# The last batch's weighted sum, projection, addition and output by quarters of its columns

**Trace summary.** The page is one execution under the profiler, slowest core; times in us unless marked ns, Lnnn a source line. Parts: engine busy times, 40 slices in busy tenths (PEclk is TensorE's granted clock), DMA queues, the critical chain, the costliest instruction groups (busy, mean ns, idle before and its releaser), DMA issues.

```text
span 819.4 us, 12497 instructions
## 1 busy us (share of the span) xinstructions
PE 768.2 (94%) x3860; PEld 600.7 (73%) x3860; DVE 641.0 (78%) x1669; ACT 581.5 (71%) x1212; POOL 237.0 (29%) x734
## 2 busy tenths in 40 slices
PE   5999999999999999999979999989998988999996
PEld 4788887766888999888856666556777366888874
DVE  4888876698878888878789999976885666878773
ACT  4445554797766666765789999985775847787872
POOL 5554530000000000004056565345771033333310
PEclk9999999999999999999999999999999999999999
DMA  7600000000000000000000000001000000111011
GB/s 221 166 1 1 1 1 0 1 1 0 1 1 1 1 0 1 1 1 1 0 1 1 2 1 1 1 2 52 0 2 1 0 1 1 31 36 38 29 40 39
DMA packets 21467, 13.92 MB, mean 17 GB/s; under 512 B 749, under 2 KB 19866, under 8 KB 21402
## 3 DMA queue, kind: packets, MB, share of 16 engines
q1 hardware_dynamic: 21402, 13.13, 5.5%
HBM read 8.94 MB, written 4.19 MB: 16 GB/s over the span
## 4 chain that ended last, share of the span: by engine, by line
PE 66%; DVE 15%; ACT 10%; issue 7%; DMA 1%; POOL 1%; SPq 0%; DVEq 0%; ACTq 0%; POOLq 0%
PE bank L300 11%; PE bank L727 11%; PE bank L302 11%; PE bank L301 11%; ACT scratch_f L952 5%; PE bank L822 4%; PE bank L675 3%; PE bank L679 3%; PE bank L676 3%; PE bank L535 3%; PE bank L745 3%; DVE x_stream L1476 2%; DVE scratch_f L1460 2%; DVE scratch_f L1358 1%; DVE scratch_r L1659 1%
## 5 line engine op out<-in xcount | busy, mean ns | idle before, releaser
L952 ACT ACTIVATE scratch_f<-bank,lstm_bias 128x512 f32<-128x512 f32 (+1 forms) x252 | 145.4, 638 | 24.0 <-PE bank L679 16.8
L267 POOL TENSOR_TENSOR ln_diff<-ln_stats 128x4 f32<-128x4 f32 x64 | 16.0, 250 | 436.1 <-DVE ln_stats L256 436.1
L293 ACT ACTIVATE scratch_f<-x_stream,ln_bias,ln_rstd 128x128 f32<-128x128 f32 x256 | 104.7, 483 | 13.5 <-POOL ln_bias L285 13.5
L727 PE MATMUL bank<-scratch_f 128*128 128x512 f32 (+3 forms) x256 | 95.9, 517 | 4.2 <-DVE scratch_f L1460 4.2
L300 PE MATMUL bank<-col_hi,scratch_r 128*128 128x512 f32 (+1 forms) x252 | 93.5, 371 | 4.3 <-ACT scratch_f L952 3.3
L302 PE MATMUL bank<-col_hi,scratch_r 128*128 128x512 f32 (+1 forms) x252 | 92.9, 368 | 0.0
L301 PE MATMUL bank<-col_lo,scratch_r 128*128 128x512 f32 (+1 forms) x252 | 92.8, 368 | 0.0
L300 PE MATMUL bank<-adjT_hi,scratch_r 128*128 128x512 f32 x192 | 79.7, 415 | 3.2 <-DVE col_lo L1312 2.2
L1025 ACT ACTIVATE scratch_f<-scratch_f,soft_bias 128x512 f32<-128x512 f32 (+3 forms) x128 | 80.7, 633 | 0.6 <-DVE soft_bias L1647 0.5
L727 PEld LDWEIGHTS bank<-scratch_f 128*128 128x128 f32 x256 | 46.2, 189 | 44.0 <-issue 37.1
L301 PE MATMUL bank<-adjT_lo,scratch_r 128*128 128x512 f32 x192 | 76.2, 397 | 0.0
(11 more groups left out here) (206 smaller groups left out, 1914.0 us busy)
## 6 DMA issues: line engine op xcount, KB each, us to landing
x_stream<-in_x SPq DMA_DIRECT2D x16, 256.0 KB, 4.9
out_x<-x_stream SPq DMA_DIRECT2D x16, 256.0 KB, 2.3
adj_rows<-in_adj SPq DMA_DIRECT2D x2, 1024.0 KB, 6.3
scratch_f<-in_L_gnn_Whh SPq DMA_DIRECT2D x1, 768.0 KB, 9.4
scratch_f<-in_L_gnn_W SPq DMA_DIRECT2D x2, 128.0 KB, 2.4
scratch_f<-in_L_gnn_Wqkv SPq DMA_DIRECT2D x1, 192.0 KB, 3.0
scratch_f<-in_L_gnn_Wg SPq DMA_DIRECT2D x2, 64.0 KB, 5.9
gat_w<-in_L_gnn_W SPq DMA_DIRECT2D x1, 64.0 KB, 1.7
```

The lines of the kernel that those rows point to most:

```text
L293: i = act.activation(N[:, st.ring(lag, ring), c, :], X[:, bass.ds(b, 1), c, :].rearrange("p o d -> p (o d)"), ACT.Relu, bias=nbias[:, r, c ...
L727: mm = pe.matmul(bank[7][:, t0:T], N[:, r, c, :], PT[:, c, t0:T], start=(c == 0), stop=(c == CH - 1))
L952: i = act.activation(tile_view(TG[:, k, g, :], p), tile_view(bank[4 * k + g], p), ACT.Tanh, bias=lstm_bias[:, p - 1, g:g + 1], scale=1.0 i ...
```

**Timings so far.**

| | us |
|---|---|
| measured, median of 3 (range) | 822.47 (822.43 to 822.75) |
| the profiled execution's own time | 821.12 |
| its span in the trace | 819.4 |
| PE busy | 768.2 (94%) |
| DVE busy | 641.0 (78%) |
| ACT busy | 581.5 (71%) |
| POOL busy | 237.0 (29%) |
| mean granted TensorE clock | 0.992 |

**Reference program.**

```python
qkv = x @ Wqkv
q, k, v = jnp.split(qkv, 3, axis=-1)
scores = jnp.einsum('btd,bsd->bts', q, k) * scale + adj_mask
scores = jnp.where(causal, scores, NEG)
attn = jax.nn.softmax(scores, axis=-1)
y = jnp.einsum('bts,bsd->btd', attn, v)
return y @ Wo            # reference adds this to the stream and returns it
```

**Change tried.** For batch 15 alone, `attend` is replaced by four `last_attend(c)`, one for each 128 columns, in bank c; c takes the c+1 key chunks that reach its columns. Quarters 0 and 1 are queued at the end of the PE step before, 2 and 3 in the batch's own step. ScalarE copies each quarter as its bank is done; four `last_project(c)` write banks 4 to 7; VectorE adds each quarter and SyncE sends each in a transfer of 64 KB, where one of 256 KB stood. The other batches are as before.

```diff
--- before.py
+++ after.py
@@ -467,10 +467,13 @@
             sp.wait_ge(gat["final"], NB)
             sp.dma_start(A[:, :, :], adj.rearrange("(c p) s -> p c s", p=P)).then_inc(in_adj2, 16)
             ov = out.rearrange("b (c p) d -> p b c d", p=P)
-            for b in range(NB):
+            for b in range(NB - 1):
                 sp.wait_ge(att["final"], b + 1)
                 sp.dma_start(ov[:, bass.ds(b, 1), :, :], X[:, bass.ds(b, 1), :, :]).then_inc(out_dma, 16)
-            sp.wait_ge(out_dma, 16 * NB)
+            for c in range(CH):
+                sp.wait_ge(att["final"], NB + c)
+                sp.dma_start(ov[:, NB - 1, c, :], X[:, NB - 1, c, :]).then_inc(out_dma, 16)
+            sp.wait_ge(out_dma, 16 * (NB - 1 + CH))
 
 
         @block.gpsimd
@@ -841,6 +844,12 @@
                     pe.wait_ge(att["qt"], st.b(2) + 1)
                     scores(0)
                     scores(1)
+                if st.has(4) and st.b(4) == NB - 1:
+                    last_attend(2)
+                    last_attend(3)
+                    for c in range(CH):
+                        last_project(c)
+                    return
                 if st.has(4):
                     attend(st, att)
                 if st.has(1):
@@ -858,6 +867,29 @@
                 if st.has(3):
                     probs_t(st, att, 2)
                     probs_t(st, att, 3)
+                if st.has(3) and st.b(3) == NB - 1:
+                    last_attend(0)
+                    last_attend(1)
+
+            def last_attend(c):
+
+                if c == 0:
+                    pe.wait_ge(att["x_new"], NB)
+                    pe.wait_ge(att["nt"], NB)
+                    pe.wait_ge(att["qt"], NB)
+                    pe.wait_ge(att["u"], CH * NB)
+                pe.wait_ge(att["pt_act"] if c % 2 == 0 else att["pt_dve"], 2 * NB - 1 + c // 2)
+                cs = slice(c * P, (c + 1) * P)
+                for k in range(c + 1):
+                    mm = pe.matmul(bank[c][:, 0:P], N[:, (NB - 1) % 4, k, :], PT[:, k, cs], start=(k == 0), stop=(k == c))
+                mm.then_inc(att["ag_mm"], 1)
+
+            def last_project(c):
+                pe.wait_ge(att["ag"], NB + c)
+                cs = slice(c * P, (c + 1) * P)
+                if c == CH - 1:
+                    pe.wait_ge(att["final"], NB - 1)
+                pe.matmul(bank[CH + c][:, 0:P], AG[:, cs], w_vo[:, :], start=True, stop=True).then_inc(att["out_mm"], 1)
 
             def queries(st):
                 b, r = st.b(1), st.ring(1, 2)
@@ -1121,7 +1153,9 @@
                         exp_row(st, 4, c, att)
                 if st.has(2):
                     rows_high(st)
-                if st.has(5):
+                if st.has(5) and st.b(5) == NB - 1:
+                    last_attended()
+                elif st.has(5):
                     attended(st, 5, att)
                 if st.has(4):
                     pt_copy(st, 4, 0, att)
@@ -1134,6 +1168,14 @@
                     if st.from_(1, 4):
                         act.wait_ge(att["ag_mm"], st.b(1) - 3)
                     ln_apply(act, st, 1, 3, 4)
+            def last_attended():
+                for c in range(CH):
+                    cs = slice(c * P, (c + 1) * P)
+                    act.wait_ge(att["ag_mm"], NB + c)
+                    if c == 0:
+                        act.wait_ge(att["out_mm"], NB - 1)
+                    act.activation(AG[:, cs], bank[c][:, 0:P], ACT.Copy).then_inc(att["ag"], 1)
+
             def column(st):
                 b = st.b(0)
                 if st.from_(0, 1):
@@ -1637,7 +1679,9 @@
                 if st.has(2):
                     u_row(2)
                     u_row(3)
-                if st.has(4):
+                if st.has(4) and st.b(4) == NB - 1:
+                    last_add()
+                elif st.has(4):
                     add_out(st, att)
                 if st.has(2):
                     b, r = st.b(2), st.ring(2, 2)
@@ -1654,6 +1698,14 @@
                 b = st.b(0)
                 dve.wait_ge(att["t1"], b + 1)
                 dve.tensor_tensor(xb(b), bank[0][:, :], xb(b), ALU.add).then_inc(att["x_new"], 1)
+
+            def last_add():
+                dve.wait_ge(att["rden"], NB)
+                for c in range(CH):
+                    dve.wait_ge(att["out_mm"], NB + c)
+                    xc = X[:, NB - 1, c, :]
+                    dve.scalar_tensor_tensor(out=xc, in0=bank[CH + c][:, 0:P], scalar=rden[:, c:c + 1], in1=xc,
+                                             op0=ALU.mult, op1=ALU.add).then_inc(att["final"], 1)
 
             def low(dst, bk, high):
                 return dve.tensor_tensor(dst, bank[bk][:, :], high.bitcast(F32), ALU.subtract)
```

**Effect.** Run time stayed within half a per cent, down by 0.28%.

The changed kernel takes 818.44 us, the median of 8 runs (817.16 to 820.09); the kernel before, run beside it, 821.45 us (8 runs, 819.75 to 822.75). The ratio is 0.9972, 95% interval 0.9961 to 0.9983: faster by 0.28%, between 0.17% and 0.39%, which is 2.3 us, between 1.4 and 3.2. Where two kernels share the code of the end, their events there come at the same distance to 0.02 us; the span is given to 0.1 us, so a difference of two spans is good to about 0.1 us.

A forecast was written before the change was run, and what follows sets the result against it. PE is busy for 94%, but the change acts only on the unoverlapped drain, where the issues become the limit: last issue about 814.35 instead of 816.7, saving 2.35 us; 822.47 - 2.35 is about 820.1 us, range 819.3 to 820.9.

The forecast's parts named there:

- TensorE gets more work and is still done sooner: Last weighted sum: 20 records, 12 moved ahead of the wait at 811.16; quarter 3 ends at about 812.5 instead of 813.55.
- Copies hide behind projections: Drain: quarter 3's copy, 0.28 us instead of 0.60, hides behind projections 0 to 2; projection 3 ends about 813.5, not 815.4.
- One addition is left behind the last projection: Drain: one addition of about 0.28 us remains instead of 1.13; the last ends at about 813.95 instead of 816.64.
- The issues take over as the limit: Output: quarter 0 ready at about 813.15, four issues of 0.37 us put the last at about 814.35, 2.35 us earlier.
- A quarter of the bytes "may land slightly sooner": Output landing: perhaps slightly sooner than 2.3 us, but waits between small pieces cost a little; the two were let cancel.
- The starting time: Whole kernel: measured time of 822.47 us before the change, from which the saving of 2.35 us was taken.
- The slower side: Output: four transfers pay their 2.3 us landing one after another; span ends at 822.75, time about 825.8 us; slower, chance 0.02.

**Why the saving was forecast too small and the time too high.**

**The main cause.** The end of the kernel was a row of links that each waited for the whole batch: sum, copy, projection, addition, output. The change makes them overlap. From the last seven transposes, which both kernels run alike, to the end of the span there were 10.34 us before and 7.30 us after, and this 3.04 us can account for the whole change of the time: the medians, 821.45 and 818.44 us, are 3.01 us apart, and the timed ratio, 0.9972 with an interval of 0.9961 to 0.9983, stands for 1.4 to 3.2 us. With the early start of the first three quarters of the sum taken away the end took 8.69 us; with it kept, but all sums in one bank and all projections in another, so that ScalarE and VectorE wait for the fourth quarter, 8.57 us; with the output back in one transfer, 7.37 us. The kernel before with nothing but its output by quarters took 10.17 us. Neither the smaller transfers nor one of the two overlaps alone makes the saving.

From the kernel before to the changed one the traces add up. These are the sum and the copy in the chain that ended last (start us, us), first in the kernel before, then in the one with all sums in one bank and all projections in another, whose stretch starts at 808.13:

```profile
811.16 2.41 PE bank L727 x8
...
813.59 0.61 ACT scratch_f L1033
```

```profile
809.06 2.29 PE bank L884 x20
...
811.38 0.29 ACT scratch_f L1177
```

With the shared banks the sum ended 3.22 us into the stretch instead of 4.51, which is 1.29; the copy on the path was one quarter of 0.29 instead of the whole of 0.61, which is 0.32; the small transfers gave 0.17. Together these are 1.78 us, where that kernel saved 1.77 (10.34 - 8.57). Separate banks, and the work by quarters behind them, brought the other 1.27.

**TensorE gets more work and is still done sooner: right.** The prediction let the 20 records of the sum run at 0.126 us each straight from the transposes, with quarter 3 reached just past the old wait at 811.16 and done at about 812.5. It ran from 809.77 to 812.21 us. With a wait for all probabilities put in front of it, it started 1.37 us later in the stretch and the end moved by 1.39, so this lead did reach the end.

**Copies hide behind projections: right. One addition is left behind the last projection: close, by another path.** The last projection was put at about 813.5 and the last addition at about 813.95; they ended at 813.11 and 813.67, so 0.56 us apart and not one addition of 0.28. The chain that ended last holds one quarter of the projection (0.24 us) and then all four additions (1.13 us), where the prediction had four quarters of the projection and one addition: the additions, at 0.28 us each, were the slower row, and as the four quarters of the projection took nearly as long, 1.06 us, the end came out close. The estimate was some 0.3 us late because the records of the sum came every 0.114 us ((2.44 - 0.28) / 19), not every 0.126. Separate banks are what lets the copies start early. The Trainium skill, PSUM — Partial Sum Buffer, section "PSUM bank collisions raise a hardware error", says that TensorE writing and another engine reading the same bank at once is an error, not a stall; no run here shows that, but the run in which each engine waits for the whole bank shows what the order costs: 1.27 us.

**The issues take over as the limit: right, with the issue under-priced.** Four issues of 0.37 us from 813.15 were to put the last at 814.35; they took up to 0.43 us each but began at 812.92, and the last came at 814.26. (The forecast sum, 813.15 + 0.06 + 3 x 0.37, is 814.32 rather than 814.35.) Counted from the seven transposes it started 5.26 us in instead of 7.61, so the saving up to there was 2.35 us, as forecast. That the issues are the limit is shown by the last of the four, which started 0.59 us after the last addition; a single issue started 0.03 us after it, and that kernel lost just 0.07 us.

**A quarter of the bytes "may land slightly sooner", and this cancels against waits: the step of the saving that failed.** 64 KB landed 1.6 us after its issue where 256 KB had taken 2.3, so 0.7 us was set to nothing, and the waits between the pieces cost nothing like that: the last issue itself took 0.06 us longer. The saving at the end was 3.04 us, not 2.35. Two transfers of 128 KB landed in 1.9 us each. The Trainium skill, DMA: Bandwidth & Descriptors, section "Anatomy of one DMA — SWDGE (gpsimd) path", fits transfers that GpSimd issues with a fixed 2.0 us plus the bytes at 436 GB/s; by that an estimate is 2.15 us for 64 KB and 2.60 us for 256 KB. With the issue counted in, SyncE's transfers here took 0.43 + 1.6 = 2.03 us and 0.37 + 2.3 = 2.67 us, so the trace agrees in kind, with more for each byte: 0.64 us for the 197 kB between them, where the page's rate makes an estimate of 0.45.

**The starting time: the larger part of the miss.** The time of 820.1 us (819.3 to 820.9) was reached by taking 2.35 us off 822.47, the median of three runs that lay within 0.32 us. Eight runs of the same kernel had a median of 821.45, and the 31 beside the experiments 820.98, with 819.24 to 823.05. That starting point was 1.0 us high, and the missing 0.7 us of landing came on top: 821.45 - 3.04 is 818.41, and 818.44 was measured. Of the 1.66 us by which the forecast was high, 1.02 are the starting time and 0.69 the saving; that the two make up the miss to 0.05 us is in part luck, as the kernel before alone had medians half a microsecond apart. Luck it is too that the timed gain, 0.28%, meets the forecast 0.29%: its interval also holds the 0.37% that 3.04 us are. A range of 1.6 us was narrower than the kernel's own scatter, which could not be seen in three close runs.

**The slower side.** The way named for it, each transfer paying its landing after the one before, did not happen: four landed within 1.6 us of the last issue.

**What to carry to other kernels.**

Where a program ends in a row of dependent links with nothing beside them, cut the last unit of work into pieces, let each piece start on its own inputs and give each piece its own bank: here that turned 10.34 us into 7.30 us. Do not cut the output finer than the queue can issue: four pieces at 0.43 us each were as slow as one (7.30 and 7.37 us), two were ahead of both in the trace of one execution (6.97 us). Size the landing of the last transfer by its bytes, and take a range for the time from the scatter of many runs, or forecast the difference.

**What the runs showed that was not expected.**

The same kernel scatters by 3 us, and the scatter arises ahead of the stage that was changed. In seven traces the first output was issued between 698.6 and 702.3 us, but from there to the last seven transposes it was always 109.5 to 109.6 us. Two of them, the changed kernel and then the one with two transfers, from the view of the output tile:

```profile
L472 SPq DMA_DIRECT2D out_x<-x_stream x15: 372/372/388, 699.5 to 810.4; - x15
```

```profile
L472 SPq DMA_DIRECT2D out_x<-x_stream x15: 372/372/388, 702.3 to 813.2; - x15
```

From the first of these issues to the last it is 110.9 us in both, but they start 2.8 us apart. Around 420 us and 675 us, where TensorE has gaps, the records show a lower granted clock. These are stretches of 10 us of the changed kernel (busy us of PE, PEld, DVE, ACT and POOL, each with its count, then the granted clock, where 1.00 is the level of 2.4 GHz, the DMA share and GB/s):

```profile
410.00:420.00 10.00, 6.84 (x47) 5.54 (x46) 9.10 (x29) 6.12 (x13) 5.09 (x13) 0.94 0.01 2
420.00:430.00 10.00, 7.66 (x29) 5.53 (x29) 7.69 (x29) 9.41 (x22) 5.78 (x13) 0.72 0.00 0
430.00:440.00 10.00, 9.78 (x47) 6.07 (x46) 9.35 (x37) 8.94 (x22) 6.57 (x16) 1.00 0.00 1
```

TensorE had been busy for 6.84 of 10 us, at a mean of 0.94, before the clock fell to a mean of 0.72, which lies between its two levels of 2.4 and 1.2 GHz. The kernel before had 0.83 in the middle one of these. Whether this makes the scatter was not tried. The mean clock of a whole run does not explain it: of the 31 runs of the kernel before, the 18 at 0.992 had spans of 818.5 to 821.3 us. And part of the scatter is there earlier, as a row score product near 409 us started between 407.9 and 410.1 us in the traces.
